# Perceiver, two layers: the weighted sums of the memory attention moved behind the next pair's first scores

## What was changed

Both weighted sums of a pair now stand behind the first scores of the next pair. In all pairs but the first and the last, each is laced with one unit of the next pair's memory: 64 small matmuls in two halves, the unit's first and second four matmuls behind each, then the 32 small ones of the last keys and the unit's last four matmuls. The scores wait for the copied-out units half by half instead of for all of them at the start. The turn of the last probabilities comes after unit 7, the sums of the exponentials get a second buffer, and the load of the last values is issued after the moves of the values.

```diff
+            def memory_in_parts(pr, o):
+                pe.wait_ge(S["d_chi"], pr + 1)
+                b = open_dve(("mem", pr, o))
+                bank = b[:, :].rearrange("p (a c) -> p a c", a=2)
+                def run(n):
+                    if n < 2:
+                        for k in (2 * n, 2 * n + 1):
+                            for w_ in (wmh, wml):
+                                mm(bank, w_[:, o // 4, k, tl(o % 4)], cth[:, k, :, :], start=(k == 0 and w_ is wmh), stop=False,
+                                   skip_group_check=True)
+                    else:
+                        pe.wait_ge(S["d_clo"], pr + 1)
+                        for k in range(4):
+                            last = mm(bank, wmh[:, o // 4, k, tl(o % 4)], ctl[:, k, :, :], start=False, stop=(k == 3),
+                                      skip_group_check=True)
+                        last.then_inc(dve_bank_full, 1)
+                return run
...
             def attention_scores(bb):
                 for half in range(2):
+                    on_dve(("mem", bb // 2, 3 + half))
+                    on_act(("mem", bb // 2, 1 if half == 0 else OT1 - 1))
...
-            def weighted(bb):
+            def weighted(bb, beside=None):
...
+                run = (lambda n: None) if beside is None else memory_in_parts(*beside)
...
                 for blk in range(2):
                     part(...)
+                    run(blk)
...
+                run(2)
...
-                on_dve(("mem", pr, 4))
-                on_act(("mem", pr, OT1 - 1))
                 pe.wait_ge(q_full[pr % 2], 16 * (pr // 2 + 1))
                 pe.wait_ge(S["d_self"], pr + 1)
                 attention_scores(b0)
-                if pr:
-                    weighted(b0 - 1)
                 if at_edge(pr):
+                    if pr:
+                        weighted(b0 - 2)
+                        weighted(b0 - 1)
                     value_blocks(b0)
-                fill(2, 3)
+                else:
+                    weighted(b0 - 2, (pr + 1, 2))
+                    weighted(b0 - 1, (pr + 1, 3))
                 attention_scores(b1)
...
+                fill(7)
                 prob_tail(pr)
-                fill(7)
-                weighted(b0)
+            weighted(2 * PAIRS - 2)
             weighted(2 * PAIRS - 1)
...
 # VectorE
-                if pr:
-                    weighted(b0 - 1)
...
                     turn_values(pr)
-                    memory(pr + 1)
+                    for o in (2, 3):
+                        weighted(b0 + o - 4)
+                        memory(pr + 1, (o,))
...
-                weighted(b0)
                 if pr == PAIRS - 1:
+                    weighted(b0)
...
 # SyncE, in each pair
-                    load_pair(pr + 1)
+                    load_keys(pr + 1)
                 if not at_edge(pr):
                     move_values(pr)
+                if pr + 1 < PAIRS:
+                    load_tails(pr + 1)
```

More of the change, by code:

```diff
@@ L395, in perceiver, with sums_of @@
         prob_turn = [prob_turn, two_moved[:, 1].rearrange("p (j b n) -> p j b n", j=4, b=2)]
+        def sums_of(pr):
+            return small[:, 24 + 16 * (pr % 2):32 + 16 * (pr % 2)]
         def at_edge(pr):
@@ L1689, in exponentials @@
                     fn(RDa["p"][:, g, 320 * (bb % 2):320 * (bb % 2) + 289], b[:, 0:289], ACT.Exp, bias=small[:, 16 + x:17 + x], scale=HD1 ** -0.5,
-                       accum_out=small[:, 24 + x:25 + x]).then_inc(act_bank_free, 1)
+                       accum_out=sums_of(bb // 2)[:, x:x + 1]).then_inc(act_bank_free, 1)
             def out_rows(pr):
@@ L2466, in weighted @@
                                 b[:, 0:256].rearrange("p (g d) -> p g d", g=4),
-                                small[:, 24 + 4 * i:28 + 4 * i].unsqueeze(2).to_broadcast([128, 4, 64]), ALU.mult
+                                sums_of(bb // 2)[:, 4 * i:4 * i + 4].unsqueeze(2).to_broadcast([128, 4, 64]), ALU.mult
                                 ).then_inc(dve_bank_free, 1)
@@ L2527, in _ @@
                     dve.wait_ge(act_bank_full, UA.at[("ot", pr - 1)] + 1)
-                step(v.reciprocal(small[:, 24:32], small[:, 24:32]))
-                weighted(b0)
+                step(v.reciprocal(sums_of(pr), sums_of(pr)))
                 if pr == PAIRS - 1:
+                    weighted(b0)
                     standardise(4, 0, lambda: weighted(b1))
@@ L2783, in _, with load_keys @@
             spill, value_rows = dram["spill"], dram["value_rows"]
-            def load_pair(pr):
+            def load_keys(pr):
                 if pr >= 2:
                     sp.wait_ge(S["d_self"], pr - 1)
-                    sp.wait_ge(dve_bank_full, UV.at[("pv", 2 * (pr - 2) + 1)] + 1)
                 sp.dma_start(RDa["k"][:, pr % 2].rearrange("p (g o) t -> p g (o t)", g=2), spill[0:2, pr].rearrange("g p n -> p g n")
                              ).then_inc(k_full[pr % 2], 16)
-                for i in range(2):
-                    sp.dma_start(RD["vtail"][64 * i:64 * i + 33, pr % 2], value_rows[2 * pr + i]).then_inc(tail_full[pr % 2], 16)
                 if pr >= 2:
@@ L2796, in load_pair, with load_tails @@
                              ).then_inc(q_full[pr % 2], 16)
+            def load_tails(pr):
+                if pr >= 2:
+                    sp.wait_ge(dve_bank_full, UV.at[("pv", 2 * (pr - 2) + 1)] + 1)
+                for i in range(2):
+                    sp.dma_start(RD["vtail"][64 * i:64 * i + 33, pr % 2], value_rows[2 * pr + i]).then_inc(tail_full[pr % 2], 16)
             load(D_FIRST)
@@ L2826, in _ @@
             sp.wait_ge(act_bank_full, UA.at[("dq", 1, 3, C2 - 1)] + 1)
-            load_pair(0)
+            load_keys(0)
+            load_tails(0)
             def load_sums(n):
```

## What the kernel has to compute

```python
def _L1_xattn_ref(x, memories, ln_g, ln_b, Wq, Wkv, Wm, Wo, bo):   # x [32, 32, 512], memories [32, 257, 512], 16 heads of 64
    ...
    q = _split_heads(xn @ Wq)
    kv = xn @ Wkv
    k = _split_heads(kv[..., :INNER])
    v = _split_heads(kv[..., INNER:])
    mem = _split_heads(memories @ Wm)
    k = jnp.concatenate([k, mem], axis=2)
    v = jnp.concatenate([v, mem], axis=2)
    dots = jnp.einsum('bhid,bhjd->bhij', q, k) * scale
    attn = jax.nn.softmax(dots, axis=-1)
    out = jnp.einsum('bhij,bhjd->bhid', attn, v)
    out = out.transpose(0, 2, 1, 3).reshape(b, n, h * d)
    return out @ Wo + bo
```

## Baseline

| What | us |
|---|---|
| median of three runs | 2051.91 |
| the profiled execution's own time | 2051.98 |
| its span | 2050.2 |
| TensorE matmul busy in the span | 1970.7 (96%) |
| VectorE / ScalarE busy | 1237.9 / 874.4 |
| TensorE busy in the pairs, 1312 to 1805 us (493 us) | 474.24 |
| VectorE / ScalarE busy there | 254.88 / 160.24 |

### One profiled run, no edit

One profiled execution on the slowest core, in us unless ns is written; L12 is line 12 of the kernel. 1 busy time (PEld: TensorE's weight loads), 2 busy tenths in 40 slices (PEclk: granted clock), 3 DMA queues, 4 the chain that ended last, 5 costly groups with the idle time before them and its releaser, 6 DMA issues. The chain is left out here.

```text
span 2050.2 us, 34616 instructions
## 1 busy us (share of the span) xinstructions
PE 1970.7 (96%) x14134; PEld 1429.1 (70%) x14134; DVE 1237.9 (60%) x2088; ACT 874.4 (43%) x2059; POOL 118.9 (6%) x134
## 2 busy tenths in 40 slices
PE   7999999899999999999999999999999999989999
PEld 6864455578878888854445788777777777774677
DVE  6456489463355888899999511265454454548553
ACT  4224443253333333489997432233232332333342
POOL 0000000000000000110000000011101010100122
PEclk9999999999999999999999999999999999999999
DMA  7210000121110110120002235477577584743001
GB/s 269 75 58 1 1 2 3 43 98 52 41 43 21 42 62 21 62 82 21 21 1 83 65 123 148 140 202 194 149 199 197 147 215 126 201 141 98 1 0 42
DMA packets 124573, 178.93 MB, mean 87 GB/s; under 512 B 12144, under 2 KB 81264, under 8 KB 123952
## 3 DMA queue, kind: packets, MB, share of 16 engines
q1 hardware_dynamic: 114336, 162.03, 26.4%
q10 hardware_dynamic: 10080, 14.68, 2.7%
HBM read 124.91 MB, written 29.75 MB: 75 GB/s over the span
## 5 line engine op out<-in xcount | busy, mean ns | idle before, releaser
L1584 ACT ACTIVATE R<-R 128x64 f32<-128x64 f32 x896 | 217.0, 342 | 3.4 <-DVE R L2309 3.4
L1315 ACT ACTIVATE R<-bank 128x512 f32<-128x512 f32 (+1 forms) x134 | 79.8, 599 | 323.4 <-PE bank L973 224.4
L970 PE MATMUL bank<-cth,wmh 128*128 128x512 f32 x512 | 207.2, 405 | 5.3 <-ACT arena L1689 3.3
L970 PE MATMUL bank<-cth,wml 128*128 128x512 f32 x512 | 200.3, 391 | 0.0
L540 PE MATMUL bank<-XN,arena 128*128 128x512 f32 x320 | 147.2, 612 | 0.0
L973 PE MATMUL bank<-ctl,wmh 128*128 128x512 f32 x512 | 137.3, 390 | 0.0
L970 PEld LDWEIGHTS bank<-cth,wmh 128*128 128x128 f32 x512 | 96.1, 188 | 35.7 <-issue 14.3
L540 PE MATMUL bank<-Y,arena 128*128 128x512 f32 x256 | 116.4, 600 | 1.7 <-ACT H L1627 1.7
L1689 ACT ACTIVATE arena<-bank,small 128x289 f32<-128x289 f32 x128 | 62.9, 501 | 126.5 <-issue 125.2
L540 PEld LDWEIGHTS bank<-XN,arena 128*128 128x128 f32 x320 | 60.9, 196 | 71.1 <-issue 70.7
L973 PEld LDWEIGHTS bank<-ctl,wmh 128*128 128x128 f32 x512 | 96.1, 188 | 20.6
(11 more groups left out here) (442 smaller groups left out, 4242.4 us busy)
## 6 DMA issues: line engine op xcount, KB each, us to landing
Y<-value_turn SPq DMA_DIRECT2D x168, 128.0 KB, 3.1
H<-in_ctxT SPq DMA_DIRECT2D x30, 512.0 KB, 5.1
arena<-in_L_attn_mlp_w SPq DMA_DIRECT2D x8, 1024.0 KB, 5.3
probs<-R SPq DMA_DIRECT2D x14, 512.0 KB, 2.9
probs<-R ACTq DMA_DIRECT2D x14, 512.0 KB, 4.9
R<-probs SPq DMA_DIRECT2D x56, 128.0 KB, 4.0
R<-probs ACTq DMA_DIRECT2D x56, 128.0 KB, 4.7
R<-value_rows SPq DMA_DIRECT2D x32, 132.0 KB
```

The source lines that it names most:

```text
L970: mm(bank, w_[:, o // 4, k, tl(o % 4)], cth[:, k, :, :], start=(k == 0 and w_ is wmh), stop=False)
L1315: fn(dst, src, ACT.Copy).then_inc(act_bank_free, 1)
L1584: last = fn(into[:, x // 2, h, :, x % 2], RC["Ey"][:, t, h, :], ACT.Copy, scale=RC["Ex"][:, t, h, 8 * j + x:8 * j + x + 1])
```

## Forecast, written ahead of the run

TensorE was taken to set the pace, busy 474 of 493 us in the pairs. Some 10 us of idle won and 10 us of switches lost nearly cancel: 2049 us, range 2037 to 2061, no change that counts.

## Measured

The edit cost 0.68% of the run time.

The kernel takes 2064.63 us (median of six runs, 2062.42 to 2067.91) where the kernel before takes 2049.92 us beside it: a ratio of 1.0068, 95% interval 1.0051 to 1.0084. It is slower by 14.7 us, outside the range of the prediction.

What follows compares the result with a forecast made beforehand.

Steps and rivals of the forecast that it cites:

- some 10 us of TensorE's idle time won by lacing: At weighted sums and scores: of 11.9 us idle (8.1 and 3.8 us), most should go, some 10 us.
- some 10 us lost on switches between small and full matmuls: In 14 laced pairs: five more small blocks each, at about 0.15 us per block, cost 10 us.
- no new wait of size should come of the change: VectorE's chain keeps its length and TensorE reaches the next bank hardly earlier, so no sizeable new wait.
- the irregular stalls go: In the stretch of 224 small matmuls: lacing puts full ones between, so most of 11.9 us idle goes.
- the 3.8 us before the scores: TensorE idle before the scores, counted with 8.1 us before the weighted sums as idle the change could win.
- TensorE runs out of instructions there: In the stretch of 224 small matmuls: TensorE waits for no other engine; the 1.29 us inside the scores included.
- The price of a switch: Going from small to full matmuls and back costs about 0.15 us per small block, an estimate.
- the four matmuls that should take 0.96 us: Full matmuls just before the small ones: they take 1.00 us instead of 0.96, part of the switch price.

## Afterwards

### Why the prediction was wrong

It forecast no change that counts, 2049 us in 2037 to 2061: some 10 us of TensorE's idle time won by lacing, some 10 us lost on switches between small and full matmuls. (The two cancel to the 2051.91 us known then; the 3 us below that are not worked out.) The kernel became slower by 14.7 us, to 2064.63. Over the fourteen laced pairs TensorE's idle time, which should have fallen by 10 us, rose by 0.4, and its busy time rose by 15.3.

**Main cause: a new wait, which took the place of the idle time that the lacing won.** The laced memory unit's wait for cth, ScalarE's rounded copy of the next context, stands at the head of the first weighted sum, which doesn't need it. The kernel before had a whole weighted sum between unit 7 and the next scores, and the copies of unit 7 and of cth (0.60 and 1.90 us) ran under it and the scores; the change moved that sum away. So TensorE stood 1.07 us in every laced pair, until 0.2 us after cth was written. With that wait alone moved to the first full matmul that reads cth, 32 small matmuls later, the kernel took 2055.2 us, 9.5 us less, and only 0.33 us of the wait was left in each pair. The sentence that no new wait of size should come of the change is the step that failed: it followed VectorE's chain and the bank of unit 0, and not the wait that the helper makes at its start.

**That the irregular stalls go was right, and the gain was there under the new wait.** The 8.6 us before the weighted sums, in pieces of up to 1.7 us and at changing places, do not appear in the laced pairs once the wait is moved: there TensorE waits 4.7 us for cth, 2.2 us for a ScalarE copy, and for nothing else. Its idle time over the fourteen pairs was then 6.9 us, where it was 16.9 us before the change and 17.3 us with the wait at the head of the sum. That this is the 10 us of the forecast is partly luck: of the 3.8 us before the scores, which the sum counted, 2.5 us stand in the first pair, which is not laced, and 3.3 us of waits for ScalarE's exponentials, which it did not count, went too. With both sums whole and unlaced behind the scores the stalls came back, 10.4 us in ten places. The prediction's reason, that TensorE runs out of instructions there, holds for most of them, by their place and time: eight stalls of the kernel before, 5.9 us in its laced pairs, end 2.4 to 2.7 us after a transfer of instructions began, at the same place in each group of 256 instructions. Five more, 4.5 us, stand at the start of the sum behind unit 7; what they wait for is open.

**The price of a switch was right in kind and too small.** It was put at 0.15 us for a block of small matmuls between full ones and 10 us in all, with five more blocks in a pair. The same 192 small and 24 full matmuls took 10.29 us with seven blocks in a pair, 9.59 with five and 9.12 with three, so 0.29 us a block. TensorE's busy time over the fourteen pairs rose by 15.3 us, which is 0.22 us for each of the 70 blocks more; the first and last pairs give a little back, and over the span it is 12.8 us. One reason for the low price is what it was measured against: the four matmuls that should take 0.96 us take 0.91 where no switch is near (1408.06 to 1408.97 us in the kernel before). With the wait moved, busy time was 14.8 us up and idle time 10.0 us down over the laced pairs, and the difference is what remained: 2055.2 against 2050.4 us of the kernel before. The Trainium skill, "TensorEngine Tiling (Array Packing)", section Key Properties, says that changing the tiling mode drains TensorE. The trace fits that, with 0.29 us for the way there and back; no run tells the drain from other costs of a switch.

**Behind the new wait stood the next limit.** A second loop holds the pair near 30 us: unit 0 to unit 7, ScalarE's copy, cth, then on VectorE the low halves, maxima, transposes, sums and copies, the second maxima, and ScalarE's exponentials, which free the bank of unit 0. In the kernel before, TensorE waited for those exponentials in seven pairs, and from one such wait to that of the next pair it was 29.96 us (1346.20 to 1376.16). With the wait moved and the full matmuls drawn together, so that five or three blocks of small ones were left in a pair, TensorE's busy time fell by 7 and 12 us against seven blocks with the same wait, and the time by 3 and 1 us (2052.4 and 2054.4 us), as the loop held the pair at 30.07 us. With five blocks and VectorE's maxima moved ahead of a sum and a copy these waits were gone, a pair without a stall took 29.34 us, and the time was 2048.9 us, not to be told from 2050.0 before. So no form that was run, even without the new wait and with fewer switches, came out faster than the kernel before by more than the noise.

### What to carry to other kernels

When a helper that interleaves work opens with a wait, that wait acts on whatever is issued first, so put each wait at the first instruction that needs it, and check what the moved work had covered. Lacing small matmuls with full ones removes stalls in long runs of small ones, but each block costs, here 0.2 to 0.3 us; count the blocks. Before counting idle time as gain, look for the loop with the next shortest period: here waits of some 0.3 to 0.7 us in seven pairs showed it beforehand.

### What the runs showed of the hardware

An engine's wait for a semaphore can be listed as "issue". The same 1.07 us stood as "issue" in thirteen pairs and as a wait for cth (1.19 us) in one; with the wait moved to another instruction, all fourteen were named. The regular size and the start 0.2 us after a producer's end gave it away, not the label.

Long runs of small matmuls stall at irregular places: with 224 in one run and both sums whole behind the scores, ten stalls of together 10.4 us, the longest 2.5 us; with full matmuls behind each sum (runs of 128 and 96), five of together 2.4 us; with runs of 96 and less under the late wait, none in two forms and one of 0.28 us in the form with VectorE's maxima first.

By their place and time most of these stalls are waits for instructions. The profile of the kernel before lists a DMA queue of their own for them:

```profile
q8 instruction: 113, 1.85, 0.4%
```

That is 113 transfers of 16 KB for the 28969 instructions that TensorE has on record with its weight loads, one for 256. Numbered from 0 in order of time, the instruction behind each of eight stalls in the laced pairs before the change is number 193 or 194 of a group of 256, and such a transfer began 2.4 to 2.7 us earlier. One of them is the 1.29 us inside the scores, up to 1529.63 us, with a transfer begun at 1527.13 us. With both sums whole behind the scores seven of the ten stalls, 8.7 us, end at that place, 2.4 to 2.9 us after a transfer began. The Trainium skill, "Runtime: NRT & Kernel Launch", section Instruction fetch mechanics, holds that the cost of crossing a border between blocks of instructions is mostly hidden. In runs of small matmuls the trace does not agree: it shows up to 1.3 us at such a border before the change, and 2.5 us with both sums whole.
